# The order of scores, value products and the turn of the maxima in a causal attention loop on TensorE

## The diff under test

In every second step of a pair (`n % 4 == 1`), and only in the causal loop, both scores of that step are issued earlier: the first ahead of the value products, the second behind them and ahead of the turn. The turn stands last in the step. The next step leaves out the score that it issued before. In step 1, which has neither value products nor a turn, the order stays as it was.

```diff
@@ -1434,8 +1434,11 @@
                     i.then_inc(sem("att_t"), 1)
-                if causal and 0 < n <= steps:
+                second = causal and n % 4 == 1 and n < steps
+                if causal and 0 < n <= steps and n % 4 != 2:
                     scores(n - 1, 1)
+                if second:
+                    scores(n, 0)
                 v = pv_due(width, n)
                 if v is not None:
@@ -1462,6 +1465,8 @@
                     i.then_inc(sem("att_pv"), 1)
+                if second:
+                    scores(n, 1)
                 if m is not None:
 
                     warm(f"att{width} {n} maximum")
@@ -1482,7 +1487,8 @@
                         pairs_loaded(pe, width, p)
-                    scores(n, 0)
+                    if not second:
+                        scores(n, 0)
                     if not causal:
                         scores(n, 1)
```

## The program it belongs to

```python
# _L2_attn_ref, T = 512 tokens, N_HEAD = 16
q, k, v = split(h @ w_qkv + b_qkv)            # per head: T x 8
s = q @ k.T / sqrt(8), masked above the diagonal
y = softmax(s) @ v
x = x + ga * (y @ w_out + b_out)
```

## The kernel as it stood

| | |
|---|---|
| time, median of 3 | 321.03 us (321.01 to 321.18) |
| the profiled execution | 322.42 us |
| its span, slowest core | 320.6 us (cores 316.3 to 320.6) |
| TensorE busy | 295.2 us, 92% |
| VectorE busy | 190.6 us, 59% |
| ScalarE busy | 144.4 us, 45% |
| GpSimd busy | 39.6 us, 12% |
| chain that ended last | PE 65%, DVE 19%, ACT 6%, issue 4% |
| granted TensorE clock, slowest core | 0.987 |

### Profiler output for the unedited kernel

How to read it: one execution, slowest core, us unless ns; L and a number is a source line. 1 busy time by engine, 2 the same in 40 slices (tenths; PEclk the granted TensorE clock), 3 DMA queues, 4 the chain that set the end, 5 groups by cost and what they waited for, 6 DMA issues and landing times.

```text
span 320.6 us, 5865 instructions; the slowest of 8 cores (316.3 to 320.6 us)
## 1 busy us (share of the span) xinstructions
PE 295.2 (92%) x2330; PEld 168.9 (53%) x2330; DVE 190.6 (59%) x517; ACT 144.4 (45%) x250; POOL 39.6 (12%) x101
## 2 busy tenths in 40 slices
PE   7799999999899998899889999999999888999995
PEld 5577598547765454433333563444653322487663
DVE  0726744576656658866763346765257995356654
ACT  4213151538343556466787434322374597431131
POOL 8200001400000003533343100000001000000000
PEclk9969999999999999999999999999999999999999
DMA  7999008600009005540000030000026300000000
GB/s 160 311 341 277 4 4 214 224 41 4 4 18 301 4 2 158 122 116 0 1 2 1 2 131 0 2 0 0 0 77 155 99 0 0 2 2 0 3 0 33
DMA packets 14509, 22.55 MB, mean 70 GB/s; under 512 B 3815, under 2 KB 12105, under 8 KB 13770
## 3 DMA queue, kind: packets, MB, share of 16 engines
q1 hardware_dynamic: 14192, 22.04, 23.7%
q10 hardware_dynamic: 290, 0.14, 0.2%
HBM read 18.77 MB, written 4.46 MB: 72 GB/s over the span
## 4 chain that ended last, share of the span: by engine, by line
PE 65%; DVE 19%; ACT 6%; issue 4%; DMA 3%; SPq 1%; POOL 1%; DVEq 0%; ACTq 0%; POOLq 0%
PE banks L401 9%; PE banks L1452 5%; PE banks L1412 4%; DVE small L1630 4%; DMA wide<-in_wmod 3%; PE banks L421 3%; PE banks L1716 2%; PE banks L1717 2%; PE banks L1462 2%; PE banks L425 2%; DVE banks L1627 2%; PE banks L1434 2%; PE banks L598 1%; PE banks L1128 1%; PE banks L572 1%
## 5 line engine op out<-in xcount | busy, mean ns | idle before, releaser
L401 PE MATMUL banks<-zerosb_wide,zerosb 128*128 128x256 bf16 x423 | 59.2, 280 | 1.7 <-POOL zerosb_wide L2498 1.3
L401 PEld LDWEIGHTS banks<-zerosb_wide,zerosb 128*128 128x128 bf16 x423 | 40.4, 101 | 15.8 <-issue 6.0
L1627 DVE CUSTOM_DVE_ANT_0 banks<-banks,const 128x128 f32<-128x128 f32 (+3 forms) x64 | 30.4, 514 | 12.2 <-PE banks L1412 11.6
L1533 ACT ACTIVATE wide<-banks 128x1024 f32<-128x1024 f32 (+3 forms) x44 | 34.3, 791 | 6.4 <-PE banks L1434 5.5
L1412 PE MATMUL banks<-tiles 128*128 128x512 bf16 (+4 forms) x96 | 27.8, 330 | 6.6 <-DVE small L1627 3.6
L1452 PE MATMUL banks<-wide 128*64 128x512 f32 (+3 forms) x128 | 23.6, 455 | 0.0
L1412 PEld LDWEIGHTS banks<-tiles 64*128 64x128 bf16 (+1 forms) x96 | 8.2, 94 | 29.0 <-DVE small L1627 12.2
L1434 PE MATMUL banks<-tiles 128*128 128x512 bf16 (+4 forms) x96 | 22.0, 329 | 0.9 <-ACT tiles L1533 0.4
L1630 DVE TENSOR_REDUCE small<-banks 128x1 f32<-128x512 f32 x32 | 20.0, 684 | 2.8 <-PE banks L1412 2.7
L435 ACT ACTIVATE sq<-banks 128x256 f32<-128x256 f32 x18 | 6.9, 384 | 30.5 <-PE banks L421 30.1
L1590 POOL TENSOR_SCALAR_AFFINE_SELECT wide<-wide 128x256 f32<-128x256 f32 x32 | 12.6, 407 | 20.6 <-ACT wide L1533 20.0
(11 more groups left out here) (498 smaller groups left out, 550.3 us busy)
## 6 DMA issues: line engine op xcount, KB each, us to landing
tiles<-image SPq DMA_DIRECT2D x20, 128.0 KB, 3.1
f<-in_L_ffn_f SPq DMA_DIRECT2D x1, 2048.0 KB, 16.1
f<-in_f_down SPq DMA_DIRECT2D x1, 2048.0 KB, 21.1
turned<-in_f_turned SPq DMA_DIRECT2D x1, 1728.0 KB, 9.2
wide<-in_wmod SPq DMA_DIRECT2D x1, 1152.0 KB, 10.1
f<-in_stack_const SPq DMA_DIRECT2D x1, 1152.0 KB, 10.4
wide<-in_mask SPq DMA_DIRECT2D x1, 1024.0 KB, 5.8
image<-tiles SPq DMA_DIRECT2D x4, 192.0 KB, 3.0
```

The costliest lines, as they stand in the source:

```text
L401: nc.tensor.matmul(ps[place["bank"]][:, 0:256], zerosb[:], zerosb_wide[:], start=True, stop=True)
L1533: nc.scalar.activation(exp_tile(width, t)[:, :, o:T], banks[:, t_banks(t), o:T], ACT.Exp).then_inc(sem("att_exp"), 1)
L1627: nc.vector.tensor_tensor_reduce(ps[S_BANK[half]][:, 0:L], ps[S_BANK[half]][:, 0:L], k("causal")[:, T - L:T], 1.0, -3.0e38, ALU.add, ALU.m ...
```

## Timing with the edit

Change in run time: +1.4%.

With the change the kernel takes 325.69 us, the median of 4 executions (324.67 to 325.89), beside 321.02 us (320.10 to 321.18, 4 executions) before: a ratio of 1.0135 with a 95% interval of 1.0097 to 1.0173. It is slower by 4.7 us, with 3.1 to 5.6 us inside the interval.

What follows compares the result with a forecast made beforehand. The prediction took TensorE and the chain of turn, ScalarE copies and transposed scores to bound the loop. Steady pairs 1.6, filler pair 0.4 and first turn 0.8 made 2.8 us, less overlap 2.7: 323.7 us, range 322.1 to 324.9.

Steps and rivals of the forecast that it cites:

- the sum: Lateness added up: four steady pairs 1.6 us, pair with fillers 0.4, first turn 0.8; together 2.8, less overlap 2.7.
- the same TensorE work: In the loop: VectorE's earlier input gains nothing, as the next score it needs still stands behind unchanged TensorE work.
- The turn's lateness: In a steady pair the turn moves 0.4 us later (0.09 + 0.16 + about 0.15), copies and transposed scores with it.
- The chain that was named: In each pair: turn, two ScalarE copies, then first transposed scores, without slack; their weight load waited for the copy.
- The forecast's small terms: Outside the steady pairs: first turn 0.8 us on the path, pair with four fillers 0.4, last pair nothing.
- The first turn: Now behind a score needing a later maximum and behind four warming products: about 1 us later, 0.8 counted.
- The pair with four fillers: The pair with four filler products ahead of its turn: again 0.4 us.
- The last pair that the change reaches: At its turn it waits for GpSimd anyway, so the change costs nothing there.
- The other side: VectorE's late start sets the period; TensorE's 0.6 us idle per steady pair goes, giving 318.6 us; faster held at 0.09.

## Looking back

### Why the prediction was wrong

**What the change cost.** It was forecast slower, at 323.7 us with a range of 322.1 to 324.9; it measured 325.69 beside 321.02. The direction was right and the size was not: 2.7 us forecast, 4.7 measured. The attention loop itself grew by 3.3 us, from 52.85 to 56.17 us, on every core whose clock stayed full in it.

**The main cause of the 3.3 us** is that TensorE works longer on the same instructions, 0.42 us more a steady pair (5.21 and 5.63 us busy). Ahead of the change four small products of 64 rows, two scores and the two halves of the transposed scores, ran side by side in the engine's two row halves, right behind the turn (the products that turn the row maxima into rows), and held it for 0.27 us together. The change takes both scores out. The first, alone between full-height products and behind a wait for a fresh maximum, costs 0.30 us, and its leaving gave back 0.01 us. The second costs 0.21 us ahead of the turn, and its leaving gave back 0.10. With ScalarE's second copy of the turned maxima left out of both kernels, so that no transposed scores of a steady pair waited for ScalarE, the change's loop was still 2.65 us the longer.

The Trainium skill, "TensorE: Matmul & The Clock Gate", section "Part 3: Packing small matmuls — row/col tiling", says that products placed in different row groups run concurrently; the trace agrees, with four of them, two in each row half, started within 0.12 us. The Trainium skill, "TensorEngine Tiling (Array Packing)", section "Key Properties", says that changing the tiling mode drains the engine. The trace fits that: two 256-column scores side by side between full-height products took 0.21 us and one took 0.21 us as well. No run here separates the drain from the product's own latency.

**The step that failed.** Two terms of the sum were too small, and one was missing. The turn of a steady pair was to be late by 0.4 us: 0.09 for the wait of the first moved score, 0.16 for that score and about 0.15 for the second. The wait came as forecast. But 0.16 us is what a score of 128 columns had held the engine for, and the moved ones have 256: each held it for 0.21 us (155.65 to 155.86, 156.88 to 157.09). So the turn is late by 0.51. The prediction also said that the next score stands "behind the same TensorE work" as before. It is the same list of instructions and not the same work: from a pair's short score (128 columns, ahead of the value products) to the first score behind the next value products it was 2.57 us (148.99 to 151.56) and is 2.96 (155.41 to 158.37). The rows of the group of four were in the trace read for the prediction and their overlap was not priced. The missing term is the 1.4 us beyond the loop's 3.3, told of at the end of this section.

**The turn's lateness.** The chain that was named, from the turn over ScalarE's copies to the first transposed scores, is real: a pair lost just what its turn was late by, 0.51 us with the change, 0.30 with the first score alone moved ahead and 0.21 with both scores moved behind the value products. But it is not what most of the loss hangs on. With one copy left out, and the chain with it, 0.40 of the 0.51 us a pair stayed; the chain adds 0.11.

**The forecast's small terms.** The first turn moved by 1.1 us, as forecast (1 us). Together with the pair behind it, which the forecast held for a steady one, it cost 1.1 us where 0.8 + 0.4 was forecast. The pair with four fillers, products of zeros, ahead of its turn cost 0.48 us beside 0.4. The last pair that the change reaches was to cost nothing, since its turn waits for GpSimd; it cost 0.2, as the scores ahead of its turn are now later than GpSimd is. The loop by itself came out 0.5 us above the 2.8 us of the sum and, added to the 321.0 us before, would have left the time inside the range.

**The other side.** That VectorE's late start set the period, so that TensorE's 0.6 us of idle time a pair would be won back, was held unlikely, and it did not happen. VectorE started on the maxima of the first moved score 1.3 us sooner (0.56 us after the short score's start and not 1.82: 155.97 less 155.41, 150.81 less 148.99), and TensorE's idle time a pair went from 0.59 to 0.69 us.

**What put the time outside the range** is the 1.4 us between the loop's 3.3 and the 4.7 measured, for which the sum had no term. Three of the 16 cores profiled with the change (two executions) had a spell at half clock (0.50 granted, 1.2 GHz) of about 3.4 us in the loop, right behind the turn of the pair with fillers, which cost 1.4 us each. None of the 24 cores profiled of the kernel before, of that with one copy less, and of the one with the first score alone moved had any in the loop; neither had the eight of the change with its fillers put ahead of the waits. Of the eight with both scores behind the value products one had such a spell, at the first turn, and so had one of the eight with the change and one copy less. The time is that of the slowest core, so one such core in eight can be enough. But when the change was measured again it stood 1.0115 above the kernel before (1.0054 to 1.0176), that is 3.7 us, and its median core 3.35 us. Part of the 1.4 us may lie in the kernel before itself, which took 321.0 us in the first measurement and 321.7 and 321.6 in the two later ones. How much of the 1.4 us are the spells, and how much is chance between a few executions, stays open.

### What to carry to other kernels

Before moving a small product, look at what starts within a tenth of a microsecond of it: a product of half height that shares the array with a neighbour can be nearly free where it stands (taking out the first of two gave back 0.01 us here, taking out the second 0.10) and cost its full time alone (0.21 us here, and its wait). Price a product from one of its own size, too: the 128-column score that the forecast read held the engine for 0.16 us. An engine's idle time is worth moving work for only where something later waits on that engine; follow the chain of waits through the period first. And when a wait is moved, move the fillers that covered it along with it: here 0.43 us of the first turn's 1.1 were lost only because four warming products stood behind the new wait instead of inside it.

### What the runs showed of the hardware

On some cores the granted clock fell to half (0.50, 1.2 GHz) although TensorE's gaps just ahead of it were only 0.66 us and less. Why on these cores and not on others, no run here shows. The change measured again, timeline of the fourth core at the pair with fillers; the value products at 161.44 take 1.83 us, where they take 1.08 at full clock:

```profile
159.06 0.21 PE L1412 MATMUL banks<-tiles 64*128 64x128 bf16 x1 [0.37 <-DVE small L1633]
...
159.62 0.53 PE L1412 MATMUL banks<-tiles 64*128 64x128 bf16 x2 [0.24 <-DVE small L1633]
160.30 0.28 PE L1412 MATMUL banks<-tiles 64*128 64x256 bf16 x1 [0.15 <-DVE small L1633]
...
161.44 1.83 PE L1455 MATMUL banks<-wide 128*64 128x512 f32 x4
```

Three gaps of 0.37, 0.24 and 0.15 us lie ahead of it, and the last is new with the change. Six of the eight cores had the same gaps and kept the full clock. With the fillers put inside the waits none of eight cores had such a spell in the loop, but five of the eight had one at 15 to 22 us of the span, as cores of the kernel before had, too. With both scores moved behind the value products a spell came on one core of eight at the first turn, 0.7 us behind the idle time ahead of the two scores there (columns as in the timelines above, the sixth core):

```profile
129.70 0.53 PE L1412 MATMUL banks<-tiles 64*128 64x256 bf16 x2 [0.56 <-DVE small L1632]
...
131.26 1.70 PE L401 MATMUL banks<-zerosb_wide,zerosb 128*128 128x256 bf16 x7
```

Seven fillers took 1.70 us where the change's undisturbed trace has 0.93. The same gap of 0.56 us passed without a spell on the seven other cores, and on all 16 profiled with the change. With the change and one row copy left out, one core of eight had a spell at the first turn, too, half a microsecond behind the same gap.
